# A relational graph layer on one core: step blocks wait by a table of tile blocks, and ScalarE scales the gathered rows

### What is the reference?

```python
x = layernorm(x + L0(x))            # nodes as 6250 groups of 8; one 8x8 matrix for each edge type
h = relu(rgcn(x, W1, root1, b1))
x = layernorm(x + log_softmax(rgcn(h, W2, root2, b2)))

def rgcn(x, W, root, b):            # 8 relations, 16 -> 16
    msg  = (x @ W[edge_type])[src]                   # for each edge
    norm = 1 / max(cnt[dst, edge_type], 1)           # for each edge
    return segment_sum(msg * norm, dst) + x @ root + b
```

### What was edited?

A table `need` is added: for each of the 110 step blocks, the number of tile blocks that must be scaled before it may start, worked out from the tile of its last step. PE loads that number ahead of every step block and waits for it, the last six included. DVE does no scaling and waits for no landing any more. ACT waits for the landing of a tile block and multiplies its 64 tiles one by one, each by its own column of `big0`.

```diff
+            st(nc.vector.tensor_scalar(need[:, :], step_i[:, SPAN - 1:SPAN], SPAN_BITS, None, ALU.logical_shift_right))
+            st.wait()
+            st(nc.vector.tensor_scalar(need[:, :], need[:, :], 1.0, None, ALU.add))
...
+            sp.dma_start(env.need_d.rearrange("(p j) -> p j", j=1), need[0:SPANS, :]).then_inc(tables_out, 16)
-            sp.wait_ge(tables_out, 80)
+            sp.wait_ge(tables_out, 96)
...
-                            (env.firsts0, env.first0_d), (env.gate_w, env.gate_d)):
+                            (env.firsts0, env.first0_d), (env.gate_w, env.gate_d), (env.needs, env.need_d)):
...
+        @block.scalar
+        def _(act):
+            if norm:
                 norm.act(act)
+                act.wait_ge(norm.list_read, norm.batches)
+            with act.Fori(0, TURNS) as i:
+                for b in range(RING):
+                    act.wait_ge(landed[b], (i + 1) * (16 * SPAN))
+                    for j in range(SPAN):
+                        at = rows[:, b * SPAN + j, :]
+                        last = nc.scalar.activation(at, at, ACT.Copy,
+                                                    scale=env.big0[:, bass.ds((i * RING + b) * SPAN + j, 1)])
+                    last.then_inc(scaled, 1)
...
+            def wait_tiles(m):
+                need = pe.value_load(env.needs[0:1, bass.ds(m, 1)], min_val=1, max_val=TURNS * RING)
+                pe.wait_ge(scaled, need)
             with pe.Fori(0, HOLD) as m:
-                pe.wait_ge(scaled, m + 1)
+                wait_tiles(m)
                 span(m)
-            with pe.Fori(HOLD, TURNS * RING) as m:
-                pe.wait_ge(scaled, m + 1)
+            with pe.Fori(HOLD, SPANS) as m:
+                wait_tiles(m)
                 span(m)
                 pe.sem_inc(free, 1)
-            with pe.Fori(TURNS * RING, SPANS) as m:
-                span(m)
...
-            with dve.Fori(0, TURNS) as i:
-                for b in range(RING):
-                    m = i * RING + b
-                    at = rows[:, b * SPAN:(b + 1) * SPAN, :]
-                    nc.vector.tensor_copy(scale_ps, env.big0[:, bass.ds(m * SPAN, SPAN)]).then_inc(scale_ready, 1)
-                    dve.wait_ge(scale_ready, m + 1)
-                    dve.wait_ge(landed[b], (i + 1) * (16 * SPAN))
-                    nc.vector.tensor_tensor(at, at, scale_ps.unsqueeze(2).to_broadcast([P, SPAN, FEAT]),
-                                            ALU.mult).then_inc(scaled, 1)
-                    span(m)
-            with dve.Fori(TURNS * RING, SPANS) as m:
+            with dve.Fori(0, SPANS) as m:
                 span(m)
```

More of the change, by code:

```diff
@@ L37 @@
 STEPS = 7040
-SPAN = 64
+SPAN_BITS = 6
+SPAN = 1 << SPAN_BITS
 SPANS = STEPS // SPAN
@@ L165, in stage_edges @@
         gate_w = s.sb("gate_w", [P, 2], I32)
+        need = s.sb("need", [P, 1], I32)
         got = s.sb("got", [P, SPAN // PARTS, P], I32)
@@ L230, in _ @@
             sp.wait_ge(idx_out, 32)
-            sp.wait_ge(tables_back, 80)
+            sp.wait_ge(tables_back, 96)
             sp.wait_ge(dst_stored, 48)
@@ L921, in stage_layer @@
         ps = s.ps("ps", [P, 8 * 512])
-        free, claimed, started, hot_ready, multiplied, added, scale_ready, scaled, root_in, other_in, bias_added = map(
-            s.sem, ("free", "claimed", "started", "hot_ready", "multiplied", "added", "scale_ready", "scaled",
+        free, claimed, started, hot_ready, multiplied, added, scaled, root_in, other_in, bias_added = map(
+            s.sem, ("free", "claimed", "started", "hot_ready", "multiplied", "added", "scaled",
                     "root_in", "other_in", "bias_added"))
@@ L929, in stage_layer @@
         lane_ps = ps[:, 2 * 512:2 * 512 + P]
-        scale_ps = ps[:, 3 * 512:3 * 512 + SPAN]
         acc, root = env.acc, env.root
@@ L965, in _ @@
                     fetch(pool, rows[:, b * SPAN:(b + 1) * SPAN], table, idx[:, b], SPAN, landed[b])
-        if norm:
-            @block.scalar
-            def _(act):
+        @block.scalar
+        def _(act):
+            if norm:
                 norm.act(act)
+                act.wait_ge(norm.list_read, norm.batches)
[7 more added lines that the diff above has]
+                    last.then_inc(scaled, 1)
         @block.tensor
@@ L1158, in gnn_layers @@
     env.gate_d = dram("gate_d", (GATES,), I32)
+    env.need_d = dram("need_d", (SPANS,), I32)
     env.table0 = dram("table0", (NODES0 * TYPES0, ROW0))
@@ L1173, in gnn_layers @@
         env.firsts = s.sb("firsts", [1, GROUPS], I32)
+        env.needs = s.sb("needs", [1, SPANS], I32)
         with ExitStack() as early:
```

### What did one profiled run look like?

The page is one execution under the profiler, slowest core; times in us unless marked ns, Lnnn a source line. Parts: engine busy times, 40 slices in busy tenths (PEclk is TensorE's granted clock), DMA queues, the critical chain, the costliest instruction groups (busy, mean ns, idle before and its releaser), DMA issues. The chain is left out here.

```text
span 19954.9 us, 176031 instructions
## 1 busy us (share of the span) xinstructions
PE 8832.7 (44%) x35275; PEld 7745.8 (39%) x35276; DVE 3970.6 (20%) x4654; ACT 265.0 (1%) x590; POOL 13732.8 (69%) x14217
## 2 busy tenths in 40 slices
PE   6565054444444444444445444444444444444444
PEld 2343054344334433444344333443344434443444
DVE  2223921111111111111112211111111111111113
ACT  1000000000000000000000000000000000000000
POOL 1672877777777777777770577777777777777760
PEclk9556555555555555555555655555555555555555
DMA  2122100000000000000000300000000000000000
GB/s 80 53 53 97 9 8 7 7 7 7 7 7 7 7 7 7 7 7 7 7 7 1 64 7 7 7 7 7 7 7 7 7 7 7 7 7 7 7 6 7
DMA packets 659119, 295.78 MB, mean 15 GB/s; under 512 B 351447, under 2 KB 628204, under 8 KB 657794
## 3 DMA queue, kind: packets, MB, share of 16 engines
q0 software_dynamic: 455680, 168.10, 7.7%
q1 hardware_dynamic: 202690, 124.50, 2.5%
q10 hardware_dynamic: 402, 0.09, 0.0%
HBM read 207.97 MB, written 87.17 MB: 15 GB/s over the span
## 5 line engine op out<-in xcount | busy, mean ns | idle before, releaser
L108 POOL DMA_INDIRECT l_rows<-table,l_idx x13312 | 12862.2, 966 | 4952.9 <-issue 4054.7
L988 PE MATMUL l_ps<-l_rows,l_hot 128*128 x28160 | 6326.9, 375 | 0.0
L988 PEld LDWEIGHTS l_ps<-l_rows,l_hot 128*128 128x128 f32 x28160 | 6137.4, 330 | 395.0 <-issue 395.0
L985 PE MATMUL l_ps<-l_zero 1*128 1x128 f32 x3520 | 1339.9, 482 | 9697.2 <-issue 9627.7
L985 PEld LDWEIGHTS l_ps<-l_zero 1*128 1x128 f32 x3520 | 872.8, 306 | 9835.7 <-issue 9758.4
L1019 DVE TENSOR_TENSOR all_big<-all_big,l_ps 128x128 f32 x1760 | 506.8, 288 | 10839.5 <-PE l_ps L988 10839.5
L1025 DVE TENSOR_TENSOR l_hot<-l_ps,all_local 128x1024 f32<-128x1024 f32 x1760 | 2123.7, 1217 | 5.8 <-issue 5.6
L108 POOL DMA_INDIRECT s_rows<-table,s_idx x832 | 785.6, 944 | 320.7 <-issue 251.3
L1038 DVE TENSOR_TENSOR l_rows<-l_rows,l_ps 128x1024 f32<-128x1024 f32 x208 | 254.0, 1221 | 3542.8 <-DMA l_rows<-table,l_idx 3542.2
L514 PE MATMUL s_ps<-s_zero 1*128 1x512 f32 x448 | 343.8, 906 | 440.1 <-issue 378.2
L517 PEld LDWEIGHTS s_ps<-s_rows,s_hot 128*128 128x128 f32 x1792 | 373.4, 317 | 140.8 <-issue 140.8
(11 more groups left out here) (172 smaller groups left out, 1815.0 us busy)
## 6 DMA issues: line engine op xcount, KB each, us to landing
l_rows<-table,l_idx POOLq DMA_INDIRECT x13312, 2.3
table<-midt_out SPq DMA_DIRECT2D x49, 512.0 KB
table<-x1t_out SPq DMA_DIRECT2D x48, 512.0 KB, 2.7
table<-ed_out SPq DMA_DIRECT2D x48, 320.0 KB, 2.1
s_rows<-table,s_idx POOLq DMA_INDIRECT x832, 2.6
idx_d<-ed_typ SPq DMA_DIRECT2D x2, 3328.0 KB, 9.4
l_idx<-idx_d SPq DMA_DIRECT2D x208, 32.0 KB, 1.8
ed_typ<-in_edge_type_dram SPq DMA_DIRECT2D x2, 2912.0 KB
```

The costliest lines, as they stand in the source:

```text
L108: pool.indirect_dma_start(out=out[:, j, :], out_offset=None, in_=table, in_offset=bass.IndirectOffsetOnAxis(ap=idx[:, j:j + 1], axis=0)).t ...
L985: nc.tensor.matmul(sums[g % 2], zero[:, :], zero[:, :], start=True, stop=False, skip_group_check=True)
L988: last = nc.tensor.matmul(sums[g % 2][:, bass.ds((v % GROUP) * FEAT, FEAT)], hot[:, g % 2, j, :], rows[:, bass.ds(v // GROUP, 1), :].rearr ...
```

### How fast was the old version?

| | us |
|---|---|
| median of 3 runs | 19951.57 |
| lowest and highest run | 19948.39, 19953.89 |
| the profiled execution, its time | 19956.64 |
| the profiled execution, its span | 19954.9 |

### What was expected?

POOL's gather issue sets the pace (79.92 us a tile block), leaving two tails. Each falls from 417.8 to 101.7 us: 19956.6 - 632.2 = 19324.4, less 5.1 for the median, predicts 19319, range 19295 to 19405.

### Faster or slower?

Change in run time: -3.2%.

| | us |
|---|---|
| before, median of 4 runs | 19952.73 |
| after, median of 4 runs (19300.30 to 19306.03) | 19305.60 |
| ratio after to before, 95% interval | 0.9675 [0.966, 0.9691] |
| predicted, with range | 19319 [19295, 19405] |

A forecast was written before the change was run, and what follows sets the result against it.

The forecast's parts named there:

- Where the time would come from: Both layers' ends: seven step blocks behind the last landing; tail 417.8 us to 101.7, two layers giving 632.2.
- The counts: Waits of step blocks 105 to 109: counts 101, 102, 102, 103, 104, so 106 and 107 share the 102nd tile block.
- ScalarE's part: Scaling of a 64-tile block on ACT: 17.5 us, bounds 13.8 and 58.9, below the gather's 79.92.
- From scaling to first matmul: PE's start behind a scaling's end: 3.4 us, the old 4.65 less 1.22 for building `hot`.
- The count's load: PE's load of the new count: 2.0 us added where step blocks follow each other, bounds 0 and 2.1.
- The step block itself: PE's and DVE's work in the tail: 58.85 us a step block, 60.9 with the count's load.
- ScalarE as the bound: Rival, ACT's scaling loop: slower than before from 82.6 us a block; at 1.5 us a tile some 22740 us; chance 0.05.
- ACT's accesses slow the gather: Rival, POOL's 13312 gathers: each ns costs 13.3 us, 47 ns eat the gain, 20 ns give 19585; chance 0.06.
- it gets faster: Rival, POOL's gather without DVE's copies and multiplications: 300 us on top, 19020 us; chance 0.03.
- the first stage's added work: Two DVE instructions and SP's added DMAs: half a us at most if uncovered, 2.4 us if both covers were gone.

The follow-up runs named there:

- the two halves alone: Whole change but old waits kept: 20007.9 us, tail 429.4; whole change but VectorE scaling as before: 19987.2 us, tails 419.2 and 419.3; before 19986.6.
- half counts: Whole change with a count for every half step block (32 steps), so TensorE waits twice in each: 19272.87 us, 39.3 less than the changed kernel.
- where it was forced: Whole change, but ScalarE scales each tile in eight instructions of 2 columns instead of one of 16: 22805.6 us in a single run.

### Why was the prediction right?

The forecast was 632 us of gain and 647 were measured; the mechanism is the predicted one in both layers. The parts of the tail in turn, second layer:

- **Where the time would come from.** Seven step blocks behind the last landing, four of which remain: shown by the tails, 417.8 to 93.9 us, by POOL's unmoved pace, and by the two halves alone, which give 429 and 419.
- **The counts.** 106 and 107 share the 102nd tile block: the 24.10 us before 106 and none before 107 say so, and counts that are one higher cost one period of the gather.
- **ScalarE's part** was mis-sized: 17.5 us a block predicted, 12.80 measured, below even the 13.8 that the prediction took for its small end. I had put 216 ns and a register instruction of 57 one behind the other. The instructions are recorded with 292 ns, longer than that, but 64 of them take 12.80 us, 200 ns each: they overlap by some 92 ns, and the register instruction (46 ns, below) adds nothing that shows. The Trainium skill (ScalarE: Activation LUTs, What ACT_TABLE_LOAD costs) had it: 186 + 13 + 93 - 93, the estimate of 199 ns that the prediction set beside its own number. The trace agrees, with 292 ns for one and 200 back to back.
- **From scaling to first matmul** was 4.65 us (18935.90 to 18940.55), as before, and not 3.4. The building of `hot` that I took off now begins at 18917.21, 18.7 us ahead of the scaling's end, and the 4.65 stayed, so it had been hidden before too.
- **The count's load** was mis-sized: 2.0 us predicted by the load of eight step numbers. PE's queue, by line:

```profile
L1008 PEldq TENSOR_LOAD <-all_needs x220: 302/307/318, 2456.3 to 19115.9; - x110
L1008 PEldq FUSED_REGOPS  x220: 151/151/168, 2456.6 to 19116.3; - x110
```

```profile
L994 PEldq TENSOR_LOAD <-all_steps x1760: 1917/1921/1938, 2462.1 to 19168.2; - x196
```

```profile
L982 ACTq FUSED_REGOPS  x13312: 46/46/60, 2449.1 to 19093.9; - x199
```

One number takes 0.31 us where eight take 1.92.

- **The step block itself** was taken as 58.85 us, the old tail shared out among seven. PE's first matmul of step blocks 106, 107 and 109 in the kernel before:

```profile
19599.73 0.76 PE L985 MATMUL l_ps<-l_zero 1*128 1x128 f32 x2 [3.53 <-DVE l_hot L1025]
19659.03 0.76 PE L985 MATMUL l_ps<-l_zero 1*128 1x128 f32 x2 [3.53 <-DVE l_hot L1025]
...
19777.59 0.76 PE L985 MATMUL l_ps<-l_zero 1*128 1x128 f32 x2 [3.53 <-DVE l_hot L1025]
```

A step block that another follows took 59.30 us there, with 3.53 us of PE's idle time that end with `hot`; only the last, which has no pause behind it, took less, 56.3 (19777.59 to 19833.85). Now the starts lie 60.23 us apart, with 4.45 us of idle time: the count adds 0.9 us to a step block and not 2.0. With half counts, the second count of a step block stands where no other wait is near, and leaves PE idle for 3.87 us against 3.02 to 3.11 ahead of the groups around it; that is 0.8 us, of which a load and its register instruction, by the rows above, are some 0.46; the rest is not assigned.

The four step blocks take 237.0 us to the last add (19177.51 less 18940.55) instead of 241.4. Of these 4.4 us, 1.9 are three starts 60.23 us apart instead of 60.85, the dearer step block and the cheaper count taken together, and 2.6 are the last block, 56.3 instead of 58.85. With 4.7 less for ScalarE and 1.2 more for the first matmul, that is 7.9 us a layer: 101.7 becomes 93.8. Two layers make 15.8, and the sum 19319 becomes 19303, against 19305.6. So the mechanism was right; the forecast came within 14 us of the time, though ScalarE's time fell outside the bounds given for it, in part by luck: its errors are 10.4 us a layer one way and 2.5 the other.

The rivals: ScalarE as the bound is far off at 12.8 us a block, and where it was forced its price held in the second layer and was some 150 us short in the first. That ACT's accesses slow the gather is out by the two groups of POOL above, 1.248 us with them and without, and that it gets faster is out by the same. With six times the instructions the three runs without a profile took 19420.5 to 19422.3 us, and two tails of 152.5 instead of 93.9 at the pace of 1.248 us make 19423. The profiled one took 19459.8 and went at 1.251 us a gather. The profiled execution with the old waits, with one instruction a tile, went at 1.251 too, so the number of ScalarE's instructions isn't what sets it. On the first stage's added work nothing was isolated; the sum leaves 2 us for it, below what the runs tell.

### What carries over to other kernels?

When a producer is the bound, look at what is left to do behind its last delivery: a wait by the same number ("block m for block m") that is safe but not true can leave much work there that the consumer had time for earlier. To take it away, every engine on the way to the consumer must lose the early wait, also an engine that only passes by it in its program order; here each half of the change alone gained nothing. Then count again which delivery ends last: here two step blocks needed one tile block, and only a finer count made the last landing matter.

### What did the runs show of the hardware?

A narrow instruction of ScalarE costs almost the same from 2 to 16 columns: back to back 200 ns with 16 (12.80 us over 64), 192 with 8 (24.57 us over 128), 187 with 2 or 3 (71.89 us over 384), while each is recorded with 281 to 292 ns. A register load of one number on TensorE's queue takes 0.31 us and one of eight numbers 1.92.

The gather's pace shows two levels 0.2% apart, 1.248 us and 1.251 us a gather. Of the eleven profiled executions that POOL alone paces, seven issued 4805 to 4808 gathers from 12500 to 18500 us, the kernels before and after among them, and four issued 4798 or 4799: those with the old waits, with every count one higher, and with two and six instructions a tile. Over 13312 gathers that is some 33 us, more than some of the effects measured here. It isn't the kernel alone: with six instructions a tile the profiled execution at the slower pace took some 38 us more than the other three runs. It isn't the chip alone: of four kernels profiled on one chip three went at 1.251 us, and the fourth (TensorE waits by the table, VectorE scales) at 1.248. That profiled execution took 19952.1 us where the kernel's median is 19987.2, close to before on that chip (19986.6). That those runs had the slower pace is likely but not shown, as they weren't profiled. Why a run has the one or the other was not tried.
